# Split-precision projection products reordered: rounded input first for all four outputs, then its residue

## The edit

In `project` each chunk's twelve products are ordered by term: for each of the four outputs the two products that read the rounded input, then for each of the four outputs the one that reads the residue. The wait before the first eight is on `hi_ready`, the wait on `lo_ready` stands before the last four. The signals on `proj_step` stay on the last product of an output, and `bank_free` stays before the first one. `output` is ordered in the same way over its four chunks, for each of the four row groups.

```diff
-            pe.wait_ge(lo_ready, split_count(i, n))
+            pe.wait_ge(hi_ready, split_count(i, n))
             for o in range(KC):
                 if k == 0:
                     bank_free(i, m * KC + o)
                 cols = slice(o * P, (o + 1) * P)
-                last = split_product(pe, proj_bank(m * KC + o), w_hi[:, m, k, cols],
-                                     w_lo[:, m, k, cols], in_hi[:, slot], in_lo[:, slot],
-                                     k == 0, k == KC - 1)
+                acc = proj_bank(m * KC + o)
+                pe.matmul(acc, w_hi[:, m, k, cols], in_hi[:, slot], start=k == 0, stop=False)
+                pe.matmul(acc, w_lo[:, m, k, cols], in_hi[:, slot], start=False, stop=False)
+            pe.wait_ge(lo_ready, split_count(i, n))
+            for o in range(KC):
+                cols = slice(o * P, (o + 1) * P)
+                last = pe.matmul(proj_bank(m * KC + o), w_hi[:, m, k, cols], in_lo[:, slot],
+                                 start=False, stop=k == KC - 1)
                 if k == KC - 1 or o == KC - 1:
                     last.then_inc(proj_step, 1)
...
             for s in range(SUB):
                 if s >= 2:
                     pe.wait_ge(out_copied, SUB * j + s - 1)
+                rows = slice(s * P, (s + 1) * P)
+                for k in range(KC):
+                    if s == 0:
+                        pe.wait_ge(y_hi_set, KC * j + k + 1)
+                    pe.matmul(aux(s + 1), y_hi[:, k, rows], w_hi[:, NP, k, :],
+                              start=k == 0, stop=False)
+                    pe.matmul(aux(s + 1), y_hi[:, k, rows], w_lo[:, NP, k, :],
+                              start=False, stop=False)
                 for k in range(KC):
                     if s == 0:
                         pe.wait_ge(y_lo_set, KC * j + k + 1)
-                    rows = slice(s * P, (s + 1) * P)
-                    last = split_product(pe, aux(s + 1), y_hi[:, k, rows], y_lo[:, k, rows],
-                                         w_hi[:, NP, k, :], w_lo[:, NP, k, :],
-                                         k == 0, k == KC - 1)
+                    last = pe.matmul(aux(s + 1), y_lo[:, k, rows], w_hi[:, NP, k, :],
+                                     start=False, stop=k == KC - 1)
                 last.then_inc(out_done, 1)
```

## The computation

```python
h = layernorm(x) * (1 + ca) + sa
prev = shift_by_one_token(h); xx = prev - h
lin = lambda mix, W: (h + xx * mix) @ W.T
r = sigmoid(lin(x_r, W_r)); decay = exp(-softplus(lin(x_w, W_w)))
k = tanh(lin(x_k, W_k)); v = lin(x_v, W_v)
alpha = sigmoid(lin(x_a, W_a)); g = sigmoid(lin(x_g, W_g))
state = state * decay_t + (alpha * k * v)_t        # scan over the tokens
mixed_t = r_t * state
y = (groupnorm(mixed) * gn_w + gn_b) * g
x = x + ga * (y @ W_out.T + b_out)
h = layernorm(x) * (1 + cb) + sb
x = x + gb * (relu(h @ W1 + b1) @ W2 + b2)
```

## Baseline

| what | value |
|---|---|
| time, median of 3 | 2649.53 us (2648.88 to 2649.54) |
| the profiled execution | 2648.47 us, span 2646.7 us |
| TensorE matmul | 2630.5 us busy (99%), 11544 matmuls |
| VectorE | 1800.5 us (68%) |
| ScalarE | 1118.2 us (42%) |
| GpSimd | 738.6 us (28%) |
| granted TensorE clock | 1.00 |
| 200 to 1330 us (attention blocks) | TensorE 1129.25 of 1130 us, VectorE 1012.36, ScalarE 767.16 |

### Its profile

The page is one execution under the profiler, slowest core; times in us unless marked ns, Lnnn a source line. Parts: engine busy times, 40 slices in busy tenths (PEclk is TensorE's granted clock), DMA queues, the critical chain, the costliest instruction groups (busy, mean ns, idle before and its releaser), DMA issues.

```text
span 2646.7 us, 35312 instructions
## 1 busy us (share of the span) xinstructions
PE 2630.5 (99%) x11544; PEld 2161.0 (82%) x11544; DVE 1800.5 (68%) x2862; ACT 1118.2 (42%) x1823; POOL 738.6 (28%) x676
## 2 busy tenths in 40 slices
PE   8999999999999999999999999999999999999999
PEld 5878888888888888888888888888888888888887
DVE  7999999998999999989754445443644454445542
ACT  6766777777677777766311111111111111111111
POOL 1333112333321133321422222222222222223222
PEclk9999999999999999999999999999999999999999
DMA  5121221111122132134312121202120221122110
GB/s 196 25 52 48 52 49 34 40 47 40 48 51 52 34 46 52 40 99 128 92 48 63 16 63 48 63 16 63 51 60 16 63 56 54 21 58 61 49 32 17
DMA packets 321573, 141.90 MB, mean 54 GB/s; under 512 B 268800, under 2 KB 268928, under 8 KB 321536
## 3 DMA queue, kind: packets, MB, share of 16 engines
q1 hardware_dynamic: 321536, 141.46, 20.5%
HBM read 75.34 MB, written 33.57 MB: 41 GB/s over the span
## 4 chain that ended last, share of the span: by engine, by line
PE 93%; DVE 4%; issue 1%; ACT 1%; DMA 0%; POOLq 0%; POOL 0%; DVEq 0%; ACTq 0%; SPq 0%
PE ps L67 31%; PE ps L69 31%; PE ps L68 31%; DVE mixed_in L1104 1%; DVE w_lo L1109 1%; PE ps L568 0%; DVE x2t L1143 0%; DVE w_lo L1124 0%; ACT w_hi L682 0%; DVE gates L1157 0%; DVE w_lo L152 0%; DVE x2t L1129 0%; DVE g_sum L1174 0%; ACT w_hi L146 0%; ACT mixed_in L674 0%
## 5 line engine op out<-in xcount | busy, mean ns | idle before, releaser
L1985 POOL TENSOR_TENSOR hid_lo<-hid,hid_hi 128x512 fp32r<-128x512 f32 x256 | 379.7, 1483 | 975.1 <-DVE hid_hi L1908 975.0
L1831 ACT ACTIVATE hid<-ps,b 128x512 f32<-128x512 f32 x256 | 176.2, 688 | 1037.9 <-PE ps L69 1037.9
L67 PE MATMUL ps<-w_hi 128*128 128x512 f32 x1520 | 592.7, 390 | 4.0 <-DVE w_lo L1109 2.0
L1908 DVE CAST hid_hi<-hid 128x512 fp32r<-128x512 f32 x256 | 111.2, 434 | 706.5 <-PE ps L69 608.7
L69 PE MATMUL ps<-w_hi,w_lo 128*128 128x512 f32 x1520 | 591.5, 389 | 0.0
L68 PE MATMUL ps<-w_lo,w_hi 128*128 128x512 f32 x1520 | 591.5, 389 | 0.0
L67 PE MATMUL ps<-w_hi,hid_hi 128*128 128x512 f32 x1024 | 398.7, 389 | 0.7 <-POOL hid_lo L1985 0.6
L68 PE MATMUL ps<-w_lo,hid_hi 128*128 128x512 f32 x1024 | 398.4, 389 | 0.0
L69 PE MATMUL ps<-w_hi,hid_lo 128*128 128x512 f32 x1024 | 398.4, 389 | 0.0
L67 PE MATMUL ps<-h_hi,w_hi 128*128 128x512 f32 x1024 | 398.3, 389 | 0.0
L68 PE MATMUL ps<-h_lo,w_hi 128*128 128x512 f32 x1024 | 398.3, 389 | 0.0
(11 more groups left out here) (135 smaller groups left out, 3403.1 us busy)
## 6 DMA issues: line engine op xcount, KB each, us to landing
x2t<-in_x SPq DMA_DIRECT2D x31, 1024.0 KB, 5.3
o<-o_stage SPq DMA_DIRECT2D x64, 256.0 KB, 2.0
x2t<-turned SPq DMA_DIRECT2D x240, 64.0 KB, 2.3
xn<-o SPq DMA_DIRECT2D x15, 1024.0 KB, 6.1
xn<-hT SPq DMA_DIRECT2D x240, 64.0 KB, 2.3
out<-x2t SPq DMA_DIRECT2D x15, 1024.0 KB, 7.9
w_raw<-in_W SPq DMA_DIRECT2D x8, 1024.0 KB, 5.8
part_tile<-in_wmod_t SPq DMA_DIRECT2D x16, 256.0 KB, 2.6
```

Of the source, the lines that this page charges most:

```text
L67: pe.matmul(acc, a_hi, b_hi, start=first, stop=False)
L1831: act.activation(hid[:, j % 2], up_bank[j % 2], ACT.Relu, bias=b1[:, j:j + 1])\
L1908: dve.tensor_copy(hid_hi[:, j % 2], hid[:, j % 2]).then_inc(hid_hi_set, 1)
L1985: pool.tensor_tensor(hid_lo[:, j % 2], hid[:, j % 2], hid_hi[:, j % 2].bitcast(F32), ALU.subtract).then_inc(hid_lo_set, 1)
```

## Expected

TensorE was taken to bound the attention half. From 2649.5 us, plus 10 us of bank bubbles, plus 3 us for later ScalarE reads, minus 1 us for the first block, came about 2661.5 us, range 2653 to 2673 us.

## Timing with the edit

The edit hardly moved the run time (+0.48%).

The kernel with the change takes 2661.86 us (median of 5, 2661.31 to 2662.11) against 2648.88 us (2648.70 to 2649.54) in the same comparison: a ratio of 1.0048, 95% interval 1.0037 to 1.0058. It is 13.0 us slower, and the 2661.5 us forecast stood 0.4 us from it. The profiled execution has a span of 2659.5 us, at a granted clock of 0.999.

A forecast was written before the change was run, and what follows sets the result against it.

The forecast's parts named there:

- TensorE bounds the attention half, so waiting for the rounded input only can win at most about 2 us: Attention half: TensorE idles about 16 us in 2646.7 us; the residue wait is 2.0 us, so the first block gains little.
- From k to a and from v to r the banks come too late, about 0.7 us a block, 10 us in all: 14 middle blocks: third output's load (k to a) and fourth's (v to r) precede bank reads, bubbles 0.55 and 0.71 us.
- The first bubble is mostly contained in the second: Each middle block: VectorE runs from its own backlog, so bubbles of 0.55 and 0.71 us together cost about 0.7 us.
- ScalarE's longer waits push its reads back and deepen the bubbles, 3 us: ScalarE waits up to 1 us for first outputs, its later reads may slip by up to 0.5 us: 3 us added.
- 1 us less for the first block: First block: the earlier start on the rounded input takes 1 us off the sum.

## Review

### Why the prediction was right, and which of its terms were wrong

The main cause of the measured 13.0 us is the earlier demand for PSUM banks. In the first chunk of a phase the new order opens the banks of the third and fourth outputs after four and six products instead of six and nine, while ScalarE and VectorE still read the previous phase's outputs at their old times. With the first chunk alone in the new order the kernel lost 8.5 us (2657.55 us); with the first chunk alone put back it lost 2.9 us (2651.98 us). The second cause is that in the last chunk outputs complete six products (1.36 us) later at most, which delays VectorE in the first blocks. With the first and last chunks both put back nothing was lost (2648.82 against 2648.86 us). The two shares make 11.4 us; the other 1.6 us appeared only with both ends of a phase in the new order.

- **"TensorE bounds the attention half, so waiting for the rounded input only can win at most about 2 us": right.** With the new order kept in the two inner chunks of a phase and in the W_out product alone, the gain was nil. The waits themselves stood in the second block, not the first.
- **"From k to a and from v to r the banks come too late, about 0.7 us a block, 10 us in all": right in mechanism, somewhat too large.** The trace with the whole change shows 0.40 us and 0.29 us in a middle block, and its period rose from 76.2 to 76.9 us, 10.1 us over 13 periods. With the first chunk alone in the new order it was 0.44 and 0.17 us, and 8.2 us over 13 periods: that is the term itself. Moving ScalarE's read of k forward removed 6.1 us of the change's loss (2655.75 us), moving VectorE's reads of v forward too removed 5.8 us more (2649.93 us). So the pauses are caused by the order of those two engines' work against that of TensorE.
- **"The first bubble is mostly contained in the second": right.** In the trace before, the two loads would have been late by 0.55 and 0.71 us. A load that is late loses its lateness less about 0.12 us, so pauses that don't touch would cost 0.43 + 0.59 = 1.02 us. With the first chunk alone in the new order TensorE lost 0.44 us at the first, the second load was then 0.29 us late instead of 0.71, and the two cost 0.61 us.
- **"ScalarE's longer waits push its reads back and deepen the bubbles, 3 us": mis-sized, and by another engine.** ScalarE's waits for outputs did grow (between 200 and 1330 us it waits 38.9 us at its reads, where it had waited for none of them), but its read of k began 0.57 us into phase a against 0.60 us before. The read that came later is VectorE's of v: 0.82 us into phase r with the whole change, 0.70 us with the first chunk alone in the new order. That deepens the pause from v to r by 0.12 us and makes 1.9 us over 13 periods (1001.3 against 999.4 us). That the late completion of outputs is what holds VectorE back there is argued, not isolated: with the first chunk put back the period was 76.2 us.
- **"1 us less for the first block": this step failed, in sign.** I took the waits for the residue as time to be won. They did go, but the first blocks are paced by VectorE and ScalarE. Late completion holds VectorE up there: it waited 1.53 us for the first output of v where it had waited for nothing, and blocks 0 to 2 took 150.6 instead of 148.1 us. With the first chunk put back, so that the outputs were only completed late, they took 150.4 us; with the first chunk alone in the new order, so that the banks were only wanted early, 148.9 us.

That the total came out within 0.4 us is luck. The sum had 10 + 3 - 1 = 12 us; the traces have 8.2 + 1.9 + 2.5 = 12.6 us. The first two terms were 2.9 us too high together and the third 3.5 us too low, and the forecast started from 2649.5 us where the kernel before took 2648.9 us.

The Trainium skill puts the sign to look for in one sentence. "Perfetto Trace Analysis", Optimization Strategy: the same gap repeating on the engine that should be saturated "can mean there isn't enough SBUF/PSUM for the next tile to be allocated". The trace agrees, with a gap of 0.40 and one of 0.29 us in each middle block. Here no bank had to be added: the gaps also closed when the readers moved forward.

### What to carry to other kernels

When products are grouped by term instead of by output, the later outputs open their banks sooner in the first chunk and the earlier outputs are completed later in the last one; with few spare banks both ends need checking. Mark in the trace when each reader empties its bank and compare with the new start of the weight load: here two loads that had come 0.10 and 0.03 us late, at no cost, came 0.52 and 0.41 us late, and that made 10 us over 13 blocks. Where the waits to be won total 2 us, put the new order only into the chunks that neither open nor close a bank, or leave it.

### What the runs showed of the hardware

- A wait costs TensorE more than the time it stands still. After the waits in the middle blocks of the kernel with the change the first matmul shows 0.50 us instead of 0.39, and the next starts 0.33 to 0.34 us later instead of 0.227: 0.11 us per pause, even where the pause itself was 0.18 us. Against the time at which the load was due (the start of the matmul before its own), 0.12 us come off: with the change, from phase v to phase r, the load was due at 755.61 us, came at 756.02 (0.41 us late), and 0.29 us were lost; from k to a it was 0.52 us late and 0.40 us were lost. In the kernel before a load came 0.10 us late, at 725.56 us, and its matmul still started on time.
- In the second block the change made a pause of 3.2 us on TensorE, and then the granted clock fell. Stretches with the change (window: length, PE busy and count, PEld, DVE, ACT, POOL, then the granted clock, DMA share, GB/s):

```profile
133.00:138.00 5.00, 1.80 (x9) 0.96 (x7) 5.00 (x10) 2.41 (x5) 0.00 (x0) 1.00 0.17 26
138.00:142.00 4.00, 4.00 (x12) 3.14 (x12) 4.00 (x7) 2.51 (x4) 0.00 (x0) 0.57 0.63 98
```

The mean of 0.57 over these 4 us is mostly the lower level, 1.2 GHz, with matmuls 0.43 us apart. The kernel before had 1.00 and 19 matmul records there instead of 12. "TensorE: Matmul & The Clock Gate", What's actually happening, in the Trainium skill says that an idle array falls to 1.2 GHz and activity brings 2.4 GHz back; the trace agrees. The 2.5 us of the first blocks don't need it: with the first chunk put back the clock stayed at 1.00 there, and those blocks took 150.4 us, nearly the same. What it costs in the kernel with the change was not isolated.
